# A four-stage graph kernel on eight cores: new head, loads in pieces, last steps per tile, and plain fp32 scores for the last graph

## The chip, the cores and the metric

One Trainium2 chip, all 8 cores, one program per core and no traffic between cores. Each core computes 4 of 32 graphs. The time of a run is that of the slowest core, in device microseconds; a kernel is told by the median of its runs.

## The reference

Each graph has 256 nodes with 128 features `x` and a weighted 256 x 256 adjacency `adj`. Four layers follow one another, each as `x = layernorm(x + layer(x, adj))`:

- front: a gate between `norm * (adj @ (norm * x @ theta))` (norm is the degree to the power -0.5) and `x @ W_h`, then elu;
- gin: `relu(((1 + eps) x + adj @ x) W1 + b1) W2 + b2`;
- gru: a 1-wide and a 17-wide convolution along the nodes, a neighbour sum weighted by `exp(-distance)`, and a GRU cell over both;
- attention: 8 heads of 16 features, `softmax(q k / 4 + adj * W_e, masked)`, times the values, times `W_o`.

Inputs, outputs and all sums are fp32.

## The kernel before, in words

Nothing is scheduled by a compiler: every engine's instruction list is written out by hand as calls such as `conv2_hi_hi(1, 0)` (graph 1, half 0) or `shift(2, 5)` (graph 2, head 5), each engine runs its list in order, and semaphores (`ready[...]`, `loaded[...]`) join them. The four graphs overlap like a pipeline: while graph 0 is in attention, graph 1 is in the gru layer, and so on. A node axis of 256 is two tiles (`t`) of 128.

**Loads.** SP issues all loads in one queue, in the order written at L272 to L284: the first third of `w0` (`w0_hom`, 64 KB), `xT` and `adj` of graph 0, then `adjT`, the rest of `w0`, small constants, `x`, then graph 1, the layer constants, graph 2, and so on. `degree(g)` on ACT (L420) sums the rows of `adj` and needs nothing else; POOL's `degree_norm(g)` (L331) makes the norm of it.

**Filler.** `keep_busy(n)` (L1224) is n matmuls of zeros that PE runs where it would otherwise wait. They read `c1_hi`, which DVE's `clear()` (L774) zeroes, and wait for the semaphore `zeros` that its first memset raises:

```python
            def clear():
                dve.memset(c1_hi[:].bitcast(F32), 0.0).then_inc(ready["zeros"], 1)
            def keep_busy(count):
                pe.wait_ge(ready["zeros"], 1)
            def masks(n):
                dve.wait_ge(loaded["adj"][n], 16)
```

`masks(n)` (L822) makes the attention mask of graph n, and stands where graph n's attention is near.

**Precision.** Most large products are made of rounded parts: `w_hi`, `w_lo`, `x_hi`, `x_lo`, each a one-pass matmul (fp32r), three per product. ACT makes the high part by a copy, DVE the low part by a subtraction. The gin layer, the values, the weighted sums and the output projection are plain fp32 matmuls, which appear in the trace as two records each. In attention, `keys(a)` and `queries(a)` project the normalised features (`x3T`) into 8 heads of 32 rows each, of which 16 hold the high and 16 the low part of q; ACT's `round_keys`, `round_queries` and DVE's `split_keys`, `split_queries` (L974, L979) make the parts. `scores(a, pair)` (L1435) multiplies two heads at a time, each in a 32-row strip of the array.

**Attention.** Per head: `scores` on PE, `shift` on DVE (adds mask or edge bias, finds the row minimum), `exponentials` on ACT (two of 128 x 256), `turn_weights` on PE (four transposes), `keep_turned` on ACT or DVE, and per four heads `weigh` on PE (L1474). The last graph's heads use edge biases that POOL makes, and more banks.

**End.** After the last `weigh`, one chain for the whole graph: `keep_sums` (ACT), `turn_sums` (PE), `divide` (DVE), `turn_o` (PE), `keep_oT` (ACT), `project` (PE), `finish_sum` (DVE), `layer_norm(3, 3)` (POOL), `finish_norm` (DVE), and the store of 128 KB.

## Time and profile before

| | |
|---|---|
| median of 3 runs | 151.4 us (151.37 to 151.88) |
| the profiled execution | 151.47 us, span of its slowest core (core 6) 149.7 us |
| spans of the 8 cores | 148.2 to 149.7 us |
| busy, core 6 | PE 136.2 us (91%), DVE 114.8 (77%), ACT 107.2 (72%), POOL 53.9 (36%) |
| chain that ended last, by engine | PE 75%, DVE 10%, ACT 7%, issue 5% |
| loads | 6.18 MB read, all in the first 24 us |

The span runs from the first to the last instruction of a core; the 1.8 us between it and the execution's time lie outside of what the engines show. The busy line shares are averages over stages: a head of some 34 us, a middle in which PE hardly stops, and an end in which several engines wait for one another. Rows below give a start, a duration, engine, line and operation; "xN" is a number of records merged into one row, and a bracket at the end is the idle time of that engine before it and what ended it.

### The profile page before, as it was taken

The page shows a single profiled execution, that of the slowest core. Times are in us where ns is not written, and L with a number is a line of the kernel's source. Part 1 is how long each engine was busy: PE and PEld are TensorE (multiplying, and loading weights), DVE is VectorE, ACT ScalarE, POOL GpSimd, SP SyncE. Part 2 cuts the span into 40 slices and gives each one's busy share as a digit, 9 for nine tenths or more (in the row PEclk, how much of TensorE's full clock was granted, in tenths as well). Part 3 has the DMA queues.
Part 4 walks back from the last instruction along what each step waited for, and adds up shares of the span by engine and source line. Part 5 has one row for each costly group of instructions (what it writes and reads, how often), then busy time and mean ns, then how long its engine had stood idle before and what let it go on. Part 6 is the DMA issues. An engine that isn't in the chain of part 4 may idle for free.

```text
span 149.7 us, 3290 instructions; the slowest of 8 cores (148.2 to 149.7 us)
## 1 busy us (share of the span) xinstructions
PE 136.2 (91%) x1111; PEld 119.1 (80%) x1111; DVE 114.8 (77%) x386; ACT 107.2 (72%) x252; POOL 53.9 (36%) x84
## 2 busy tenths in 40 slices
PE   6999799999999999999999999999999688988640
PEld 6998788999899988897997899999797475666330
DVE  5019768999789987997666788986888999998431
ACT  3233397883464779999896999998799896699110
POOL 0052553794724000212283001240051699940102
PEclk9999999999999999999999999999999999999965
DMA  2899993000000000000000000000100000000100
GB/s 47 228 292 320 317 319 135 0 2 4 0 0 0 4 0 0 2 2 4 0 0 4 0 2 0 7 0 0 38 2 0 0 0 31 10 0 2 39 0 35
DMA packets 3761, 6.91 MB, mean 46 GB/s; under 512 B 416, under 2 KB 2336, under 8 KB 3616
## 3 DMA queue, kind: packets, MB, share of 16 engines
q1 hardware_dynamic: 3744, 6.70, 14.4%
q8 instruction: 9, 0.15, 0.4%
q14 instruction: 8, 0.07, 0.1%
HBM read 6.18 MB, written 0.52 MB: 45 GB/s over the span
## 4 chain that ended last, share of the span: by engine, by line
PE 75%; DVE 10%; ACT 7%; issue 5%; POOL 1%; POOLq 1%; DVEq 0%; ACTq 0%
PE layer_bank_b L1328 15%; PE turn_bank L1470 7%; PE layer_bank_c L1228 7%; PE score_bank L1450 5%; PE att_bank L1489 5%; ACT weights L558 3%; PE layer_bank_a L1359 2%; PE node_bank L1273 2%; PE node_bank L1283 2%; PE node_bank L1290 2%; DVE weights L998 2%; PE turn_bank L1257 2%; PE node_bank L1221 2%; ACT weightsT L566 2%; PE node_bank L1402 1%
## 5 line engine op out<-in xcount | busy, mean ns | idle before, releaser
L558 ACT ACTIVATE weights<-weights,lowest 128x256 f32<-128x256 f32 x64 | 28.1, 500 | 3.9 <-DVE lowest L998 3.9
L297 POOL TENSOR_SCALAR var_eps<-moments 128x2 f32<-128x2 f32 x16 | 4.8, 298 | 49.9 <-DVE moments L814 49.7
L1470 PE MATMUL turn_bank<-consts,weights 128*128 128x128 f32 x112 | 17.3, 277 | 2.8 <-ACT weightsT L566 2.2
L998 DVE CUSTOM_DVE_ANT_0 weights<-score_bank,mask 128x256 f32<-128x256 f32 x44 | 16.4, 419 | 4.0 <-PE score_bank L1450 2.4
L1470 PEld LDWEIGHTS turn_bank<-consts,weights 128*128 128x128 f32 x112 | 12.3, 140 | 5.3 <-issue 2.6
L550 ACT ACTIVATE score_bank<-adj_in,minus_we 128x512 f32<-128x512 f32 x22 | 15.0, 688 | 1.3 <-DVE k_lo L976 1.2
L1228 PE MATMUL layer_bank_c<-c_hi 128*128 128x256 f32 x78 | 13.1, 328 | 1.2 <-DVE c_hi L775 1.2
L566 ACT ACTIVATE weightsT<-turn_bank 128x512 f32<-128x512 f32 x20 | 11.8, 592 | 2.5 <-PE turn_bank L1470 2.4
L1228 PEld LDWEIGHTS layer_bank_c<-c_hi 128*128 128x128 f32 x78 | 11.9, 230 | 1.2 <-DVE c_hi L775 1.2
L299 POOL TENSOR_TENSOR rstd<-var_eps,minus_half 128x2 f32<-128x2 f32 x16 | 11.6, 728 | 1.3
L329 POOL TENSOR_TENSOR edge<-edge,mask 128x512 f32<-128x512 f32 x10 | 11.7, 1166 | 0.8
L326 POOL TENSOR_SCALAR edge<-adj_in,minus_we 128x512 f32<-128x512 f32 x10 | 7.0, 697 | 10.7 <-DVE mask L828 10.5
L1328 PE MATMUL layer_bank_b<-c_lo,conv_hi 128*128 128x256 f32 x68 | 9.6, 287 | 0.3 <-DVE c_lo L895 0.3
L1328 PE MATMUL layer_bank_b<-c_hi,conv_hi 128*128 128x256 f32 x68 | 9.8, 290 | 0.0
L1450 PE MATMUL score_bank<-k_hi,q_minus 32*128 32x256 f32 x56 | 8.7, 328 | 0.6 <-issue 0.6
L1328 PE MATMUL layer_bank_b<-c_hi,conv_lo 128*128 128x256 f32 x68 | 9.2, 284 | 0.0
L1328 PEld LDWEIGHTS layer_bank_b<-c_lo,conv_hi 128*128 128x128 f32 x68 | 8.6, 190 | 0.5 <-DVE c_lo L895 0.5
L1328 PEld LDWEIGHTS layer_bank_b<-c_hi,conv_hi 128*128 128x128 f32 x68 | 8.6, 189 | 0.4 <-issue 0.4
L1328 PEld LDWEIGHTS layer_bank_b<-c_hi,conv_lo 128*128 128x128 f32 x68 | 8.5, 189 | 0.0
L1489 PE MATMUL att_bank<-weightsT,v_one 128*32 128x256 f32 x128 | 8.4, 385 | 0.0
L1450 PEld LDWEIGHTS score_bank<-k_hi,q_minus 32*128 32x128 f32 x56 | 5.3, 182 | 3.7 <-issue 0.9
L358 POOL TENSOR_TENSOR n_plus_x<-nT,x2T 128x256 f32<-128x256 f32 x4 | 3.7, 914 | 11.9 <-ACT nT L517 11.9
(235 smaller groups left out, 393.1 us busy)
## 6 DMA issues: line engine op xcount, KB each, us to landing
weightsT<-in_conv SPq DMA_DIRECT2D x1, 1088.0 KB, 13.7
adj_in<-in_adj SPq DMA_DIRECT2D x4, 256.0 KB, 7.4
adjT_in<-in_adjT SPq DMA_DIRECT2D x4, 256.0 KB, 7.6
consts<-in_packed SPq DMA_DIRECT2D x1, 960.0 KB, 11.4
consts<-in_packed SPq DMA_DIRECT2D x1, 576.0 KB, 8.1
xT_in<-in_xT SPq DMA_DIRECT2D x4, 128.0 KB, 7.2
x_in<-in_x SPq DMA_DIRECT2D x4, 128.0 KB, 7.1
out<-result SPq DMA_DIRECT2D x4, 128.0 KB, 2.1
```

The lines of the kernel that those rows point to most:

```text
L299: pool.tensor_tensor(dst, shifted, minus_half[:], ALU.pow).then_inc(dst_ready, 1)
L326: pool.tensor_scalar(edge[:, place], adj_in[:, a].rearrange("p t m -> p (t m)"), minus_we[:, h:h + 1], 1.0, ALU.mult, ALU.mult).then_inc(r ...
L329: pool.tensor_tensor(edge[:, place], edge[:, place], mask[:, a % 2], ALU.add).then_inc(ready["edge"], 1)
L550: act.activation(score_bank(a, h)[:], adj_in[:, a].rearrange("p t m -> p (t m)"), ACT.Copy, scale=minus_we[:, h:h + 1]).then_inc(ready["se ...
L558: act.activation(cols, cols, ACT.Exp, bias=lowest[:, h, t:t + 1], scale=-1.0).then_inc(ready["weight"], 1)
L566: act.activation(weightsT[:, h], turn_bank(a, h)[:], ACT.Copy).then_inc(ready["weightT_act"], 1)
L998: dve.tensor_tensor_reduce(out=weights[:, h % GH, cols], in0=score_bank(a, h)[:, cols], in1=bias[:, cols], scale=1.0, scalar=HUGE, op0=ALU ...
L1228: pe.matmul(lc[:, 0:N], c1_hi[:, 0:P], c1_hi[:, 0:N], start=True, stop=True)
L1328: last = pe.matmul(lb[:, 0:N], w[:, k * D:(k + 1) * D], c[:, k:k + N], start=w is conv2_hi and c is c1_hi and k == 0, stop=w is conv2_lo a ...
L1450: last = pe.matmul(score_bank(a, h)[:, t * N:(t + 1) * N], q_minus[rows, group, t * P:(t + 1) * P], k[rows, group], start=not seeded and k ...
L1470: last = pe.transpose(turn_bank(a, h)[:, k * N + t * P:k * N + (t + 1) * P], weights[:, h % GH, t * N + k * P:t * N + (k + 1) * P], const( ...
L1489: last = pe.matmul(att[rows:rows + ROWS, group * N:(group + 1) * N], v_one[:, k, h], weightsT[:, h, k * N:(k + 1) * N], start=k == 0, stop ...
```

## The change

1. **Loads.** `adj` of graph 0 is issued by ACT, ahead of everything else of ACT's; SP's list starts with `xT` of graph 0 and the whole of `w0` in one piece (192 KB). The layer constants and the constants for the split products come in five pieces (`gin_const`, `msg_const`, `conv1_const`, `gru_const`, `head_const`), and `w_hi` is rounded in three pieces.
2. **Head.** The order of the first calls changes on every engine. On DVE `masks(0)` moves from the 32nd call to the first, ahead of `clear()`. On PE the filler goes from 18 + 22 + 21 + 4 + 7 + 6 to 26 + 10 + 7 + 2 + 3 + 5 + 4 matmuls, and the first 26 stand ahead of both projections of graph 0. On ACT `degree(1)` stands ahead of `front_exp(0)`.
3. **Middle.** Calls are in another order, none added or dropped.
4. **Plain fp32 for graph 3.** Its keys, queries and scores are plain matmuls; ACT copies q and k once, scaled, into `xT_in`, and the rounding and splitting of `x3T`, q and k falls away for it.
5. **End.** The last graph's closing steps run per group or per 128-node tile, in different banks, with the store in two of 64 KB.

```diff
+PLAIN = (3,)
-            load_consts(0, D, "w0_hom")
             load("xT", xT_in[:, 0], xT[0], 0)
-            load_adj(0)
+            load_consts(0, START["bt_row"], "w0")
             load_adjT(0)
-            load_consts(D, START["ident"], "w0_het")
-            load_consts(START["ident"], LAYER_START, "front_const")
+            load_consts(START["bt_row"], LAYER_START, "front_const")
             load_x(0)
...
             def degree(g):
+                if g == 0:
+                    act.dma_start(adj_in[:, 0], adj[0].rearrange("p (t m) -> p t m", t=T)).then_inc(loaded["adj"][0], 16)
                 act.wait_ge(loaded["adj"][g], 16)
...
             def keep_x3T(a):
                 act.wait_ge(ready["x3_pT"], a + 1)
-                act.activation(x3T_hi[:], node[:, N:2 * N], ACT.Copy).then_inc(ready["x3T_hi"], 1)
+                if a not in PLAIN:
+                    act.activation(x3T_hi[:], node[:, N:2 * N], ACT.Copy).then_inc(ready["x3T_hi"], 1)
...
             def round_keys(a):
                 act.wait_ge(ready["k_p"], a + 1)
+                if a in PLAIN:
+                    act.activation(xT_in[:, 2:4], score[1][:].rearrange("p (g n) -> p g n", g=2), ACT.Copy, scale=HD ** -0.5).then_inc(ready["k_lo"], 1)
+                    return
...
             def project_heads(a, dst, w, name):
+                if a in PLAIN:
+                    for g in range(2):
+                        last = pe.matmul(dst[:, g * N:(g + 1) * N], const(w, g * P, P), x3T[:], start=True, stop=True)
+                    last.then_inc(ready[name], 1)
+                    return
...
+                if a in PLAIN:
+                    for t in range(T):
+                        for h in both:
+                            rows, group = slice(ROWS * (h % GH), ROWS * (h % GH) + HD), h // GH
+                            last = pe.matmul(score_bank(a, h)[:, t * N:(t + 1) * N], xT_in[rows, group, t * P:(t + 1) * P],
+                                             xT_in[rows, 2 + group], start=not seeded, stop=True,
+                                             tile_position=(ROWS * (h % GH), 0), skip_group_check=seeded)
+                            if t == T - 1:
+                                last.then_inc(ready["score_p"], 1)
+                    return
...
+            masks(0)
             clear()
             gate_bias_row(0)
             front_mix(0)
...
-            keep_busy(18)
+            keep_busy(26)
             project_hom(0)
-            keep_busy(22)
             project_het(0)
             front_aggregate(0)
+            keep_busy(10)
             project_het(1)
             project_hom(1)
-            keep_busy(21)
+            keep_busy(7)
             front_aggregate(1)
+            keep_busy(2)
             gin_aggregate(0)
...
             weigh(3, 0)
             weigh(3, 1)
-            turn_sums(3)
-            turn_o(3)
-            project(3)
+            turn_last_sums(0)
+            turn_last_sums(1)
+            last_turn_o(0)
+            last_turn_o(1)
+            last_project_o(0)
+            last_project_o(1)
```

Three places show what moves; a bracket names the semaphores that a row waits for.

**The start of DVE.** Names: `c_hi` is `c1_hi`, which PE's filler reads; `mask` is graph 0's attention mask. Before:

```order
L755 UNCONDITIONAL_BRANCH [waits barrier_Pool_Activation_PE_DVE_SP_release]
L775 MEMSET c_hi 128x272
L776 MEMSET c_lo 128x272
L777 MEMSET v_one 128x512
L778 MEMSET v_one 128x16 [waits setup_chain_ready]
```

And of the change:

```order
L810 UNCONDITIONAL_BRANCH [waits barrier_Pool_Activation_PE_DVE_SP_release]
L883 TENSOR_SCALAR mask<-adj_in 128x512 [waits adj0_loaded]
L830 MEMSET c_hi 128x272
L831 MEMSET c_lo 128x272
L832 MEMSET v_one 128x512
L833 MEMSET v_one 128x16 [waits setup_chain_ready]
```

The mask, with its wait for the adjacency of graph 0, now stands between the start and the memset that raises `zeros`.

**The start of PE.** The `layer_bank_c` rows are filler, the others the projections (`xT_in`) and the aggregation (`hom_in`) of graph 0. Before:

```order
L1228 MATMUL layer_bank_c<-c_hi 128x256 [waits zeros_ready]
L1228 MATMUL layer_bank_c<-c_hi 128x256 x17
L1236 MATMUL score_bank<-consts,xT_in 128x128 [waits xT0_loaded,w0_hom_ready]
L1236 MATMUL score_bank<-consts,xT_in 128x128
L1228 MATMUL layer_bank_c<-c_hi 128x256 [waits zeros_ready]
L1228 MATMUL layer_bank_c<-c_hi 128x256 x21
L1246 MATMUL score_bank<-consts,xT_in 128x256 [waits xT0_loaded,w0_het_ready]
L1246 MATMUL score_bank<-consts,xT_in 128x256
L1257 MATMUL turn_bank<-hom_in,adjT_in 128x128 [waits hom_in_ready,adjT0_loaded]
```

And of the change:

```order
L1308 MATMUL layer_bank_c<-c_hi 128x256 [waits zeros_ready]
L1308 MATMUL layer_bank_c<-c_hi 128x256 x25
L1316 MATMUL score_bank<-consts,xT_in 128x128 [waits xT0_loaded,w0_ready]
L1316 MATMUL score_bank<-consts,xT_in 128x128
L1326 MATMUL score_bank<-consts,xT_in 128x256 [waits xT0_loaded,w0_ready]
L1326 MATMUL score_bank<-consts,xT_in 128x256
L1337 MATMUL turn_bank<-hom_in,adjT_in 128x128 [waits hom_in_ready,adjT0_loaded]
```

The 22 fillers between the two projections are gone, and 8 more stand ahead of both.

**ACT, where graph 2's last exponentials meet graph 3's first.** `weights` are exponentials, `weightsT` kept transposes. Before, from graph 3's features on:

```order
L521 ACTIVATE x3T_hi<-node_bank 128x256 [waits x3_pT_ready]
L522 ACTIVATE x3T<-node_bank 128x256
L558 ACTIVATE weights<-weights,lowest 128x256 [waits shifted_ready] x2
L566 ACTIVATE weightsT<-turn_bank 128x512 [waits pv_ready,turned_p_ready]
L558 ACTIVATE weights<-weights,lowest 128x256 [waits shifted_ready] x4
L538 ACTIVATE q_round<-node_bank 128x512 [waits q_p_ready]
L534 ACTIVATE k_hi<-score_bank 128x512 [waits k_p_ready]
L566 ACTIVATE weightsT<-turn_bank 128x512 [waits pv_ready,turned_p_ready]
```

And of the change:

```order
L557 ACTIVATE x3T<-node_bank 128x256 [waits x3_pT_ready]
L600 ACTIVATE weights<-weights,lowest 128x256 [waits shifted_ready] x2
L608 ACTIVATE weightsT<-turn_bank 128x512 [waits pv_ready,turned_p_ready]
L600 ACTIVATE weights<-weights,lowest 128x256 [waits shifted_ready] x4
L578 ACTIVATE xT_in<-node_bank 128x512 [waits score_p_ready,q_p_ready]
L608 ACTIVATE weightsT<-turn_bank 128x512 [waits pv_ready,turned_p_ready]
L570 ACTIVATE xT_in<-score_bank 128x512 [waits k_p_ready]
```

The queries' copy keeps its place, the keys' copy comes one kept transpose later, and one rounding falls away.

## Rows read from the trace of the kernel before

**Rows 1.** Busy by stretch, core 6: us, then busy us (records) PE, PEld, DVE, ACT, POOL, PEclk, DMA share, GB/s.

```profile
90.00:100.00 10.00, 10.00 (x91) 9.46 (x90) 8.81 (x31) 9.50 (x24) 2.29 (x4) 1.00 0.01 2
...
120.00:125.00 5.00, 4.76 (x38) 3.92 (x38) 4.87 (x17) 4.76 (x13) 4.56 (x7) 1.00 0.00 0
```

**Rows 2.** Timeline of the head, core 6: start us, duration us, engine, line, operation.

```profile
0.72 1.28 ACT L424 ACT_TABLE_LOAD   x1 [0.72 <-PEq L1774]
...
0.85 0.28 DVE L775 MEMSET c_hi<- 128x272 f32 x1 [0.85 <-PEq L1774]
...
1.19 4.21 PE L1228 MATMUL layer_bank_c<-c_hi 128*128 128x256 f32 x18 [1.19 <-DVE c_hi L775]
...
1.63 0.42 SPq L252 DMA_DIRECT2D adj_in<-in_adj  x1
...
5.20 1.05 PE L1236 MATMUL score_bank<-consts,xT_in 128*128 128x128 f32 x4
...
5.91 3.28 PE L1228 MATMUL layer_bank_c<-c_hi 128*128 128x256 f32 x22
6.16 0.42 ACT L424 ACTIVATE adj_copy<-adj_in 128x256 bf16<-128x256 f32 x1 [4.15 <-DMA adj_in<-in_adj]
...
9.03 1.02 PE L1246 MATMUL score_bank<-consts,xT_in 128*128 128x256 f32 x4
...
9.89 1.05 PE L1257 MATMUL turn_bank<-hom_in,adjT_in 128*128 128x128 f32 x8
```

**Rows 3.** The same timeline on core 0 (two rows), then core 5 (one row).

```profile
4.68 0.60 PE L1236 MATMUL score_bank<-consts,xT_in 128*128 128x128 f32 x4
5.04 2.87 PE L1228 MATMUL layer_bank_c<-c_hi 128*128 128x256 f32 x22
...
6.38 0.42 ACT L424 ACTIVATE adj_copy<-adj_in 128x256 bf16<-128x256 f32 x1 [4.37 <-DMA adj_in<-in_adj]
```

**Rows 4.** DMA issues: what, queue, size, us from issue to landing.

```profile
consts<-in_packed SPq DMA_DIRECT2D x1, 64.0 KB, 2.4
```

**Rows 5.** Timeline of core 6, from the first layer norm to the convolution, and the mask.

```profile
14.26 0.71 POOL L299 TENSOR_TENSOR norm<-deg_eps,minus_half 128x2 f32<-128x2 f32 x1
...
26.50 0.61 PE L1236 MATMUL score_bank<-consts,xT_in 128*128 128x128 f32 x4
...
30.37 1.19 PE L1328 MATMUL layer_bank_b<-c_hi,conv_hi 128*128 128x256 f32 x8
...
33.80 2.30 PE L1328 MATMUL layer_bank_b<-c_lo,conv_hi 128*128 128x256 f32 x17 [0.26 <-DVE c_lo L895]
...
40.87 0.42 DVE L828 TENSOR_SCALAR mask<-adj_in 128x512 bf16<-128x512 f32 x1
```

**Rows 6.** Timeline of core 6, the entry of graph 3 into attention.

```profile
122.81 1.69 ACT L558 ACTIVATE weights<-weights,lowest 128x256 f32<-128x256 f32 x4
...
125.89 0.73 DVE L983 SCALAR_TENSOR_TENSOR q_minus<-q_round,consts,node_bank 128x512 fp32r<-128x512 f32 x1
...
127.33 0.38 PE L1450 MATMUL score_bank<-k_hi,q_minus 32*128 32x256 f32 x2 [0.56 <-issue]
...
128.16 0.42 DVE L998 CUSTOM_DVE_ANT_0 weights<-score_bank,edge 128x256 f32<-128x256 f32 x1 [0.34 <-issue]
...
128.63 1.71 ACT L558 ACTIVATE weights<-weights,lowest 128x256 f32<-128x256 f32 x4 [2.67 <-DVE lowest L998]
```

**Rows 7.** Timeline of core 6, from the last exponentials to the last result.

```profile
134.88 0.37 ACT L530 ACTIVATE v_one<-node_bank 128x256 f32<-128x256 f32 x1
...
138.23 2.02 PE L1489 MATMUL att_bank<-weightsT,v_one 128*32 128x256 f32 x32
...
140.31 0.60 ACT L571 ACTIVATE oT<-att_bank 128x512 f32<-128x512 f32 x1 [2.11 <-PE att_bank L1489]
...
143.33 1.22 PE L1507 MATMUL att_bank<-consts,oT_all 128*128 128x128 f32 x4 [0.47 <-ACT oT_all L575]
...
146.97 0.60 DVE L819 TENSOR_SCALAR result<-y,moments,rstd 128x128 f32<-128x128 f32 x2 [1.15 <-POOL rstd L299]
```

More of the change, by code:

```diff
@@ L208, in freed, with group_bank @@
             return T * (HEADS * a + 2 * pair - (2 if a == BATCH - 1 else 0))
+        last_sums, last_turn, last_project = (la, lc), (turned, lb), (score[0], score[1])
+        def group_bank(a, group):
+            return node if a == BATCH - 1 and group == 1 else att
         def turn_bank(a, h):
@@ L582, in _ @@
             front_gate(0)
+            degree(1)
             front_exp(0)
-            degree(1)
             front_hom(1)
@@ L618, in _ @@
             conv1_out(1)
+            seed(0, 0)
             squares(1)
@@ L714, in _ @@
             reset_gate(3)
-            exponentials(2, 0)
+            exponentials(2, 1)
             candidate(3)
@@ L802, in split_weights @@
             def split_weights(part):
-                dve.wait_ge(ready["w_hi"], 1)
+                dve.wait_ge(ready["w_hi"], part + 1)
                 cols = SPLIT_COLUMNS[part]
@@ L1445, in scores @@
                     wait(pe, "shifted", freed(a, pair))
+                if a in PLAIN:
+                    for t in range(T):
+                        for h in both:
[5 more added lines that the diff above has]
+                                last.then_inc(ready["score_p"], 1)
+                    return
                 for t in range(T):
@@ L1488, in weigh, with turn_last_sums, last_turn_o, last_project_o @@
                         rows = ROWS * (h % GH)
-                        last = pe.matmul(att[rows:rows + ROWS, group * N:(group + 1) * N], v_one[:, k, h],
+                        last = pe.matmul(group_bank(a, group)[rows:rows + ROWS, group * N:(group + 1) * N], v_one[:, k, h],
                                          weightsT[:, h, k * N:(k + 1) * N], start=k == 0, stop=k == T - 1)
                 last.then_inc(ready["pv"], 1)
+            def turn_last_sums(t):
+                pe.wait_ge(ready["oT"], BATCH + 1)
+                for g in range(2):
+                    last = pe.transpose(last_sums[t][:, g * P:(g + 1) * P], oT[:, g, t * P:(t + 1) * P], const("ident"))
+                last.then_inc(ready["o_p"], 1)
+            def last_turn_o(t):
+                pe.wait_ge(ready["o"], BATCH + t)
+                pe.transpose(last_turn[t][:, 0:P], o[:, t], const("ident")).then_inc(ready["o_pT"], 1)
+            def last_project_o(t):
+                pe.wait_ge(ready["oT_all"], BATCH + t)
+                pe.matmul(last_project[t][:, 0:D], oT_all[:, t * P:(t + 1) * P], const("wo"), start=True, stop=True).then_inc(ready["wo_p"], 1)
             def turn_sums(e):
```

403 lines of the change are left out of this document (231 added, 172 removed).

## The prediction

> **What bounds the kernel now.** I read the busy times by stretch first. From about 34 to 115 us PE has no idle time, while DVE and ACT have some [rows 1]; the same calls run there after the change, so whatever the head gains or loses reaches the end one for one. Then the timelines of the two ends. In the head PE's rows are largely filler, and the real work hangs on a chain: adjacency landed, degree, norm, `hom_in`, first aggregation at 9.89 [rows 2]. In the end, from 115 us on, ACT and DVE are as full as PE [rows 1], and after the last `weigh` only one engine works at a time [rows 7]. So there are three sums: head, entry of graph 3, closing chain. The time of the profiled execution, 151.47, is the base; the median of the runs shown is 0.07 below it.
>
> **Head: the filler starts late.** Today PE's filler starts at 1.19, right after the memset at 0.85, and has run its slow part while the loads arrive [rows 2]. In the change the memset stands behind the mask of graph 0, and the mask waits for the adjacency. So PE does nothing until the load has landed, and then has 26 fillers ahead of its first real matmul.
>
> *Landing.* The adjacency is issued at 1.63 and ACT starts on it at 6.16, 4.5 us later; on core 5 at 6.38 [rows 2, 3]. Now ACT issues it at about 0.7, where its table load stands today. With the same 4.5 us it lands at 5.2. With SP's first load as measure, 64 KB in 2.4 us [rows 4], plus some 0.9 us for 192 KB more and the shared engines, it lands at 4.0. I take 4.8, nearer to the first since both loads of SP still compete; the bounds are 4.0 and today's 6.2. A page speaks against this gain: the Trainium skill (DMA: Bandwidth & Descriptors, Issuing engines are not separate DMA queues) says that loads issued from different engines run on the same DMA engines and interleave, so that only issue time is saved. By it the landing is 5.2 and the total 0.4 higher than my sum; no row of before has a second queue to show it.
>
> *Mask and memset.* The mask takes 0.42 [rows 5], the memset to PE's first matmul 0.34 [rows 2]: PE starts 0.74 after the landing, at 5.55.
>
> *26 fillers.* The first 18 took 4.0 us from start to start of what follows, 0.22 each: the low level, 1.2 GHz. The next 22 took 3.12 [rows 2]; at 0.117 each (22 would be 2.57) that leaves 0.55, so some 5 more were slow, and the clock rose 5.9 us after PE began. On core 0 it rose after 2.9: 18 fillers in 3.49 [rows 3]. With 5.9 all 26 are slow, 5.8 us; with 2.9 half of them, 4.4. The slowest core counts, so 5.8. Then `project_hom` 0.4 and `project_het` 0.86, from 9.03 to 9.89 [rows 2]; norm and `hom_in` are long there. The first aggregation starts at 5.55 + 5.8 + 1.26 = 12.6 in place of 9.89: **+2.7**.
>
> *What is given back by the convolution.* POOL's norm of graph 1 ran at 14.26 in front of the first layer norm [rows 5]; since ACT's `degree(1)` now comes before `front_exp(0)`, it is out of the way: -0.5. `project_hom(3)` (0.44 to the next row's start) moves ahead of the turn of graph 0 into a wait, from its 26.50 [rows 5]: -0.4. Against it, ACT's first split of weights and `degree(2)` stand before `hidden(0)`: +0.1 to +0.3. Together -0.8, with `conv2` at 30.37 + 1.9. There PE waited about 0.4 for `c_lo` (9 one-pass matmuls at 0.119 after the row at 30.37 and four plain ones end near 33.4, the next starts at 33.80 [rows 5]) and about 0.2 for the neighbour sum; the new order puts all of `conv2_hi_hi` and the gin step elsewhere around these waits: -0.6. The later calls find their loads long landed, since PE is later and the pieces come earlier; I cost the pieces and the split of `w_hi` at nothing, behind the loads' lead of several us. Head: +2.7 - 0.8 - 0.6 = **+1.3**. Bounds: landing 4.0 and clock up 2.9 us after the start give -0.9; landing 6.2 with the waits of 0.6 kept give +3.3.
>
> **Middle.** Same work, other order, PE full: 0, and half a us either way.
>
> **Entry of graph 3: -1.0.** Before, q and k wait for two splits on DVE (0.73 and about as much), the first of which starts at 125.89, late; scores start at 127.33, the first shift at 128.16, the first exponential at 128.63 after 2.67 idle on ACT [rows 6]. The splits, `x3T_hi` and `x3T_lo` fall away. ACT copies q after graph 2's last exponential (124.5 [rows 6]), keeps a transpose (0.6), copies k (0.6): scores at about 126.6. A plain 256-column matmul is two records and takes 0.43 (0.86 for two, from 9.03 to 9.89 [rows 2]), a one-pass one 0.12. Keys and queries: 4 x 0.43 = 1.7 in place of 12 x 0.12 = 1.4. Scores of a head: 2 x 0.43 in place of 4 x 0.12, so +0.4 for heads side by side; that plain matmuls in strips do run side by side is shown by `weigh`, 32 records in 2.0 us [rows 7]. The first shift then starts about 1.1 after the scores, at 127.7: -0.5. From there ACT is full until the last exponential, so this carries. The copy `v_one` (0.37) moves from in front of the last exponentials to behind them, beside PE's transpose and DVE's copy [rows 7]: -0.4. The new order makes ACT do one more pair of graph 2's exponentials before 115: -0.2 to -0.8. The slower scores of pairs 2 and 3 take back +0.2. Bounds +0.5 (strips one after the other, 4 heads 3.4 us) and -2.0.
>
> **Closing chain: -1.4.** From `weigh`'s end at 140.25 to the last result at 147.57 are 7.3 us [rows 7]. Per tile: the copy of the sums covers one group, 256 columns at about 0.4 (as `v_one`) for 512 at 0.6 [rows 7] (-0.2); transposes, division, `turn_o` and its copy on half the width save 0.1 to 0.3 each (-0.7 together) and the second tile follows some 0.4 behind the first; `project` is 2 records ahead of the first sum in place of 4 in 1.22 (-0.5, less 0.3 for the second tile). On DVE the second tile's sum, statistics and moments stand behind the first's; POOL's two small operations per tile, about 1.0 us of which the power is 0.71 [rows 5], stand one behind the other, so the second root waits some 0.2; the result row is one op, -0.3. Store of 64 KB for 128: -0.1. Sum -1.4, bounds -0.8 and -1.9.
>
> **Sum.** 151.47 + 1.3 + 0 - 1.0 - 1.4 = 150.4.
>
> **Rivals.** *(A) The forecast:* the late filler eats half of what the end gains. Its own range is 149.6 to 151.4. Chance 0.45.
>
> *(B) Slower: the load that opens the filler comes no earlier.* If the two queues share the engines so that the adjacency lands at 6.2 as today, PE's first real matmul comes at 12.7 and the aggregation at 14.0, and if PE's waits around `conv2` stay, the head costs 3.3: 151.47 + 3.3 - 2.4 = 152.4. It decides from a head of +3.2 on, an aggregation after about 13.7. For it: today's landings of up to 6.38 [rows 3]. Against: 0.9 us earlier issue. Chance 0.18.
>
> *(C) Faster: the hold costs little.* Landing 4.4, clock up 4.4 us after the start: aggregation at 11.5, head +0.2: 149.3. For it: core 0's early clock. Against: the slowest of eight cores must have it. Chance 0.22.
>
> *(D) The end's gain goes to PE.* Plain scores run strip after strip, or the ACT stretch fills with the reordered copies: entry 0 to +0.5 in place of -1.0: 151.4 to 151.9. For it: only column strips in plain fp32 are shown, not row strips. Chance 0.15. (That `clear()` might not hold PE is no rival: the wait on `zeros` is in both orders.)
>
> **How the numbers follow.** A measurement of this kernel can tell about 0.5%, 0.76 us, from no change: faster is below 150.6, slower above 152.2. (A) lies 0.6 faster, 0.4 same; (C) is all faster; (D) 0.9 same, 0.1 slower; (B) 0.75 slower, 0.25 same. Faster 0.49, same 0.36, slower 0.15. The range 148.8 to 152.5 reaches from the better half of (C) to all but the worst of (B).
>
> **What would show it.** On every core PE's first matmul starts 0.7 to 0.8 us after ACT's first row on the adjacency, at 5 to 6 us and not at 1.2, and the first aggregation at 11.5 to 13.5. `conv2` of graph 0 starts 1 to 3 us after 30.37, with no wait of PE inside its 51 matmuls. Graph 3's scores are two records per tile and head, and ACT's idle time before its first exponential falls from 2.67 to about 2. From the end of `weigh` to the last result are under 6.2 us. The prediction is wrong if PE starts at 1.2; if the first aggregation is at 13 or later and the kernel is still clearly faster, the middle is not the one-for-one carrier I take it for; if scores take over 1.5 us for four heads, (D) is right.

## The result, and the profile after

The change made the kernel slower. Its median was 153.61 us, that of the kernel before on the same chip 151.64; the ratio is 1.0129, with a 95% interval of 1.0095 to 1.0164. The forecast was 150.4, with a range up to 152.5. Medians are over all executions of a kernel; ratios and intervals leave out the slow ones, in which one half of the chip took over 1% longer than the other at a lower clock, or the whole took over 1.5% more than the fastest of that kernel.

The spans and granted clocks of the eight cores show that one core did not share the loss:

```profile
core 0: 151.6 us, clock 0.976
core 1: 151.5 us, clock 0.967
core 2: 151.1 us, clock 0.967
core 3: 151.1 us, clock 0.975
core 4: 148.6 us, clock 0.990
core 5: 151.8 us, clock 0.976
core 6: 150.9 us, clock 0.975
core 7: 151.7 us, clock 0.966
```

PE's timeline of the head on core 5, the slowest (to be read against [rows 2]):

```profile
5.89 5.82 PE L1308 MATMUL layer_bank_c<-c_hi 128*128 128x256 f32 x26 [5.89 <-DVE c_hi L830]
11.55 0.61 PE L1316 MATMUL score_bank<-consts,xT_in 128*128 128x128 f32 x4
11.99 1.03 PE L1326 MATMUL score_bank<-consts,xT_in 128*128 128x256 f32 x4
13.03 1.13 PE L1337 MATMUL turn_bank<-hom_in,adjT_in 128*128 128x128 f32 x8
```

DVE's timeline there:

```profile
5.12 0.43 DVE L883 TENSOR_SCALAR mask<-adj_in 128x512 bf16<-128x512 f32 x1 [5.12 <-DMA adj_in<-in_adj]
5.55 0.28 DVE L830 MEMSET c_hi<- 128x272 f32 x1
```

So the hold is as forecast: adjacency at 5.12, mask, memset, PE 0.77 later, 26 fillers in 5.7 us, first aggregation at 13.03 instead of 9.89.

PE's timeline ahead of graph 3, on core 5 (answers to [rows 6]):

```profile
120.25 0.66 PE L1570 MATMUL turn_bank<-consts,weights 128*128 128x128 f32 x4
122.39 0.66 PE L1570 MATMUL turn_bank<-consts,weights 128*128 128x128 f32 x4 [1.48 <-ACT weights L600]
...
124.65 1.91 PE L1492 MATMUL node_bank<-x3T,consts 128*128 128x256 f32 x4
126.35 1.06 PE L1570 MATMUL turn_bank<-consts,weights 128*128 128x128 f32 x4
127.21 1.18 PE L1492 MATMUL score_bank<-x3T,consts 128*128 128x256 f32 x4
```

The row at 122.39 is `turn_weights(2, 3)`. The wait of 1.48 us ahead of it is for ScalarE's exponentials of graph 2, head 3. Before, the same 1.5 us of idle time stood as three waits, 0.29, 0.43 and 0.78, ahead of `turn_weights(2, 1)`, `(2, 2)` and `(2, 3)` (core 6):

```profile
117.11 0.63 PE L1470 MATMUL turn_bank<-consts,weights 128*128 128x128 f32 x4 [0.29 <-ACT weightsT L566]
...
118.61 0.63 PE L1470 MATMUL turn_bank<-consts,weights 128*128 128x128 f32 x4 [0.43 <-DVE weightsT L1007]
120.02 0.63 PE L1470 MATMUL turn_bank<-consts,weights 128*128 128x128 f32 x4 [0.78 <-ACT weightsT L566]
```

The busy time by stretch shows what came behind the wait of 1.48. The columns are the stretch and its length, then busy us (records) of PE, PEld, DVE, ACT and POOL, then PEclk, the share of DMA and GB/s. First core 5:

```profile
120.00:122.00 2.00, 0.91 (x7) 0.52 (x5) 1.93 (x11) 1.25 (x4) 1.82 (x3) 1.00 0.00 0
122.00:124.00 2.00, 1.61 (x15) 1.28 (x16) 1.68 (x6) 1.83 (x6) 1.92 (x3) 1.00 0.00 0
124.00:126.00 2.00, 2.00 (x8) 1.72 (x9) 1.47 (x8) 1.59 (x5) 1.73 (x4) 0.52 0.00 0
126.00:128.00 2.00, 2.00 (x9) 1.72 (x8) 0.55 (x1) 1.56 (x4) 1.92 (x3) 0.62 0.00 0
```

Then core 4, where the same wait stands at 119.13 to 120.61:

```profile
120.00:122.00 2.00, 1.40 (x14) 1.17 (x14) 1.90 (x7) 1.83 (x6) 1.92 (x3) 1.00 0.00 0
122.00:124.00 2.00, 2.00 (x16) 1.56 (x13) 1.47 (x8) 1.89 (x5) 1.73 (x4) 1.00 0.00 0
124.00:126.00 2.00, 1.99 (x18) 1.29 (x20) 1.79 (x3) 1.76 (x5) 1.92 (x3) 1.00 0.00 0
```

On seven cores the granted clock falls to 0.50 (1.2 GHz) behind the wait and stays there for about 3 to 7 us, with PE fully busy; on core 4 it stays at 1.00. In the profiled execution of the kernel before, no core falls below 1.00 from 110 to 130 us.

Scores and first exponential of graph 3 on core 5, then the closing chain (answers to [rows 6, 7]):

```profile
130.43 0.48 PE L1540 MATMUL score_bank<-xT_in 16*128 16x256 f32 x2
...
131.69 0.42 DVE L1055 CUSTOM_DVE_ANT_0 weights<-score_bank,edge 128x256 f32<-128x256 f32 x1 [0.46 <-PE layer_bank_c L1540]
...
132.16 1.31 ACT L600 ACTIVATE weights<-weights,lowest 128x256 f32<-128x256 f32 x3 [2.12 <-DVE lowest L1055]
...
142.02 1.07 PE L1590 MATMUL att_bank<-weightsT,v_one 128*32 128x256 f32 x16
142.97 1.07 PE L1590 MATMUL node_bank<-weightsT,v_one 128*32 128x256 f32 x16
...
149.53 0.34 DVE L1096 TENSOR_SCALAR result<-y,moments,rstd 128x128 f32<-128x128 f32 x1 [0.51 <-POOL rstd L368]
```

The way from one mark to the next, in us, worked out from such rows. The last column is the kernel of `e3_both`, told below, on its slowest core:

| from one mark to the next | before, core 6 | after, core 5 | after, core 4 | both edits, core 4 |
|---|---|---|---|---|
| start to first aggregation | 9.89 | 13.03 | 11.26 | 8.45 |
| to `weigh(1, 1)` | 103.05 | 102.12 | 102.11 | 102.11 |
| to `turn_weights(2, 3)` | 7.08 | 7.24 | 7.24 | 7.23 |
| to the first exponential of graph 3 | 8.61 | 9.77 | 8.30 | 8.31 |
| to the last `weigh` (its first row) | 9.60 | 9.86 | 9.87 | 9.86 |
| to the end of the last result | 9.34 | 7.85 | 7.85 | 7.86 |
| sum | 147.57 | 149.87 | 146.63 | 143.82 |

Two lines carry the loss: 3.14 in the first and 1.16 in the fourth. A core whose clock holds takes 8.3 there.

### The profile page after: what moved, and what is told of

It reads as the page before. It is cut to its first block, busy times and chain, and to the rows that moved or that the text cites. A ratio compares the mean times of both kernels' runs of the same rounds, so it can differ in the third digit from the quotient of the medians.

```text
span 151.8 us, 3249 instructions; the slowest of 8 cores (148.6 to 151.8 us)
## 1 busy us (share of the span) xinstructions
PE 136.3 (90%) x1086; PEld 117.6 (77%) x1086; DVE 111.8 (74%) x386; ACT 107.8 (71%) x255; POOL 54.6 (36%) x86
## 4 chain that ended last, share of the span: by engine, by line
PE 71%; ACT 5%; DVE 4%; issue 2%; POOL 1%; POOLq 0%; DVEq 0%
PE layer_bank_b L1410 16%; PE turn_bank L1570 9%; PE score_bank L1550 5%; PE att_bank L1590 4%; ACT weights L600 3%; PE node_bank L1370 3%; PE layer_bank_a L1441 2%; PE node_bank L1363 2%; PE node_bank L1301 2%; PE score_bank L1540 1%; PE node_bank L1353 1%; PE layer_bank_a L1398 1%; DVE x L874 1%; PE node_bank L1486 1%; PE node_bank L1492 1%
## 5 line engine op out<-in xcount | busy, mean ns | idle before, releaser
L1570 PE MATMUL turn_bank<-consts,weights 128*128 128x128 f32 x112 | 18.2, 287 | 2.4 <-ACT weights L600 2.3
L1570 PEld LDWEIGHTS turn_bank<-consts,weights 128*128 128x128 f32 x112 | 13.0, 145 | 6.0 <-issue 2.9
L1308 PE MATMUL layer_bank_c<-c_hi 128*128 128x256 f32 x57 | 11.0, 352 | 5.9 <-DVE c_hi L830 5.9
L320 POOL TENSOR_SCALAR var_eps<-moments 128x2 f32<-128x2 f32 x15 | 3.7, 245 | 32.9 <-DVE moments L869 32.6
L1308 PEld LDWEIGHTS layer_bank_c<-c_hi 128*128 128x128 f32 x57 | 9.7, 253 | 5.9 <-DVE c_hi L830 5.9
L322 POOL TENSOR_TENSOR rstd<-var_eps,minus_half 128x2 f32<-128x2 f32 x15 | 10.7, 711 | 1.2
L1410 PE MATMUL layer_bank_b<-c_hi,conv_hi 128*128 128x256 f32 x68 | 9.3, 288 | 0.0
L466 ACT ACTIVATE hom_in<-score_bank,norm 128x128 f32<-128x128 f32 x8 | 2.5, 365 | 8.6 <-PE score_bank L1316 6.8
L382 POOL TENSOR_TENSOR x_b<-x,consts 128x256 f32<-128x256 f32 x4 | 3.1, 782 | 13.9 <-DVE x L874 13.9
L1550 PE MATMUL score_bank<-k_hi,q_minus 32*128 32x256 f32 x48 | 7.4, 328 | 0.2 <-ACT score_bank L592 0.2
```

Source lines behind the costliest of these rows:

```text
L322: pool.tensor_tensor(dst, shifted, minus_half[:], ALU.pow).then_inc(dst_ready, 1)
L1308: pe.matmul(lc[:, 0:N], c1_hi[:, 0:P], c1_hi[:, 0:N], start=True, stop=True)
L1410: last = pe.matmul(lb[:, 0:N], w[:, k * D:(k + 1) * D], c[:, k:k + N], start=w is conv2_hi and c is c1_hi and k == 0, stop=w is conv2_lo a ...
L1550: last = pe.matmul(score_bank(a, h)[:, t * N:(t + 1) * N], q_minus[rows, group, t * P:(t + 1) * P], k[rows, group], start=not seeded and k ...
L1570: last = pe.transpose(turn_bank(a, h)[:, k * N + t * P:k * N + (t + 1) * P], weights[:, h % GH, t * N + k * P:t * N + (k + 1) * P], const( ...
```

## The experiments

The theory after the result had two causes: the **hold** (the filler stands behind the landing of the adjacency and the mask), and the **fall** (the new order gathers three short waits of PE into one, and half clock follows). Rivals: the loads and not the hold bound the head; plain fp32 itself, or something else of the change, lowers the clock. All times below are medians; a ratio is against the kernel before, on the same chip. "Fell" counts cores of the profiled execution whose granted clock dropped below 0.9 in the 5 us behind `turn_weights(2, 3)`. The runs g1 to g4 stand on a chip on which the kernel before took 152.0 us, those of e, f and h on two where it took 151.5 and 151.6; between them the ratios are the better measure.

| kernel | us | ratio (95%) | wait ahead of `turn_weights(2, 3)` | fell |
|---|---|---|---|---|
| after | 153.61 | 1.0129 (1.0095 to 1.0164) | 1.48 | 7 of 8 |
| e1_mask_back | 150.38 | 0.9921 (0.9903 to 0.9939) | 1.48 | 7 of 8 |
| e2_gap_filled | 152.09 | 1.0024 (1.0013 to 1.0035) | filled, 0.9 left | 0 |
| e3_both | 147.73 | 0.9744 (0.9727 to 0.9762) | filled, 0.9 left | 0 |
| e4_project_in_gap | 154.00 | 1.0180 (1.0151 to 1.0209) | 0.60 and 1.03 | 5 of 8 |
| f1_both_rounded | 147.47 | 0.9728 (0.9708 to 0.9748) | filled, 0.9 left | 0 |
| f2_both_old_tail | 149.48 | 0.9849 (0.9834 to 0.9865) | filled | 0 here |
| f3_both_adj_on_sync | 148.35 | 0.9831 (0.9759 to 0.9903) | filled | 0 |
| f4_before_mask_first | 157.07 | 1.0359 (1.0334 to 1.0383) | 0.29, 0.43 and 0.78, as before | 3 of 8 |
| g1_mask_back_old_order | 149.22 | 0.9825 (0.9740 to 0.9911) | 0.78, others of 0.61, 0.13 and 0.24 apart | 0 |
| g2_hold_short_filler | 150.30 | 0.9874 (0.9833 to 0.9916) | filled | 0 |
| g3_both_old_orders | 155.66 | 1.0236 (1.0177 to 1.0295) | as before, and filler | 0 |
| g4_filler_behind_wait | 150.97 | 0.9876 (0.9784 to 0.9968) | 1.48, filler behind it | 3 of 8 |
| h1_old_orders_and_loads | 151.74 | 0.9994 (0.9967 to 1.0022) | as before, and filler | 0 |
| h2_both_20_fillers | 148.53 | 0.9811 (0.9755 to 0.9868) | filled | 0 here |
| h3_two_fillers | 148.04 | 0.9763 (0.9747 to 0.9779) | 1.25 left | 0 |
| h4_before_one_wait | 153.09 | 1.0106 (1.0079 to 1.0133) | 1.48 | 5 of 8 |

### The two causes, one at a time and together

e1 takes the hold away:

```diff
-            masks(0)
             clear()
...
             split_nmpT(0)
+            masks(0)
             gin_norm(1)
```

> The changed kernel with VectorE's masks(0) back in its old place, so that its first memset, and with it TensorE's filler, waits for nothing. Theory (held head, and a clock that falls near 122 us because one wait of 1.48 us stands there): filler from 1.2 us, first aggregation at about 8.5 us (13.0 in the changed kernel, 9.9 before), of these 4.5 us some 2.5 to 3.5 stay to the end: 150.5 (150.0 to 151.2). The wait of about 1.5 us ahead of turn_weights(2, 3) is still there, and so is the half clock in the 5 us behind it on most cores. Rival 1 (the loads of the head bound it, not the filler): aggregation not before 11 us, 152.5 or more. Rival 2 (plain fp32 itself is what costs at the end): the same as the theory here, told apart by the other kernels.

Measured 150.38. The filler starts at 1.19, the first aggregation comes at 7.93 on the slowest core, and the fall is there as before. The core that it spared spans 145.4 us, the seven others 147.2 to 148.6. Busy time and clock on core 1, where the wait ends at 117.67 and the clock then stays at 0.50 beyond 124:

```profile
116.00:118.00 2.00, 0.52 (x5) 0.33 (x4) 1.93 (x10) 1.77 (x5) 1.92 (x3) 0.98 0.00 0
...
122.00:124.00 2.00, 2.00 (x9) 1.62 (x8) 0.19 (x1) 1.92 (x5) 1.92 (x3) 0.50 0.00 0
124.00:126.00 2.00, 2.00 (x16) 1.45 (x18) 1.33 (x3) 0.34 (x1) 1.92 (x3) 0.81 0.00 0
```

e2 leaves the hold and fills the wait:

```diff
             turn_weights(2, 2)
+            keep_busy(5)
             turn_weights(2, 3)
```

> The changed kernel with five filler multiplies (about 1.1 us) in TensorE's wait of 1.48 us ahead of turn_weights(2, 3), nothing else. Theory (the clock falls because of that one long wait): granted clock 1.00 from 118 to 130 us on all or nearly all cores, first scores of graph 3 at about 128.2 instead of 130.4, and 151.4 (151.0 to 152.0). Rival 2 (the plain products of graph 3 or the load of the moment bring the half clock, whatever stands ahead of them): clock 0.5 there as before, 153.6. Rival 3 (the held head does all of the loss, the clock nothing): clock 1.00 but 153 or more.

Measured 152.09: clock 1.00 on all eight cores from 118 to 130 us, and the rival that the plain products bring the half clock is out, since they are all still there. The gain, 1.6 us by the ratios, is less than the 2.2 expected. The core whose adjacency landed last set the time in both kernels (landings at 5.12 and 5.22), and on that core the fall had cost 9.77 - 8.30 = 1.5. Without the fall the span follows the landing: PE starts between 4.49 us (core 6, span 148.5) and 5.99 us (core 7, span 150.4).

e3 has both edits. 

> Both edits: masks(0) back in its old place, five filler multiplies ahead of turn_weights(2, 3). Theory: the two gains add, 3.1 + 2.2 off 153.6: 148.3 (147.8 to 149.2), faster than the kernel before by about 2%. If only the head counts: 150.5. If only the clock counts: 151.4.

Measured 147.73, 2.6% under the kernel before, and the spans of the cores of the profiled execution are within 0.6 us of each other (145.2 to 145.8). PE on core 4:

```profile
115.65 0.65 PE L1570 MATMUL turn_bank<-consts,weights 128*128 128x128 f32 x4
116.06 0.84 PE L1308 MATMUL layer_bank_c<-c_hi 128*128 128x256 f32 x5
117.79 0.65 PE L1570 MATMUL turn_bank<-consts,weights 128*128 128x128 f32 x4 [0.88 <-ACT weights L600]
```

Counted from e3 by the ratios, the hold alone costs 4.2 us (e2) and the fall alone 2.7 (e1). Together they cost 5.8 and not 6.9: from the first aggregation to the end of the span the changed kernel's core 5, which landed last and set the time, took 138.8 us, core 4, whose clock held, 137.3, and cores 1, 2 and 7, which landed earlier, 140.2 to 140.4. The fall's price of some 3 us on those was in part hidden behind the later landing of core 5.

### Is it the one long wait?

e4 moves `project(1)` from ahead of `turn_weights(2, 2)` to behind it.

```diff
-            project(1)
             turn_weights(2, 2)
+            project(1)
             turn_weights(2, 3)
```

> The changed kernel with TensorE's project(1) (0.7 us) moved from ahead of turn_weights(2, 2) to behind it, into the 1.48 us wait; no instruction added. Theory (the length of the one wait without a pause brings the fall; before, the same 1.5 us stood in three waits of 0.29, 0.43 and 0.78): the wait comes apart in two of about 0.5 and 0.9, the clock stays 1.00 on most cores, 151.5 (151.0 to 152.5). If the sum of the idle time in the stretch counts and not its longest piece: the clock falls as it did, 153.5.

Measured 154.00, a miss. The wait did come apart into 0.60 and 1.03, but `project(1)` came later, and with it, behind DVE's sum and norm, two further waits of 0.25 and 0.24; the idle time of the stretch rose to 2.1 us, and five cores fell. On core 6:

```profile
119.70 0.66 PE L1570 MATMUL turn_bank<-consts,weights 128*128 128x128 f32 x4 [0.60 <-ACT weights L600]
120.19 0.61 PE L1623 MATMUL att_bank<-consts,oT_all 128*128 128x128 f32 x4
121.83 0.66 PE L1570 MATMUL turn_bank<-consts,weights 128*128 128x128 f32 x4 [1.03 <-ACT weights L600]
122.74 0.44 PE L1301 MATMUL node_bank<-consts,x 128*128 128x128 f32 x2 [0.25 <-DVE x L874]
```

So a single wait of 1.48 is not needed for a fall. The time is near that of the expectation's own rival, by which the sum of the idle time counts (153.5).

g1 takes e1 and puts the calls around the wait in the order of before:

```diff
-            turn_weights(2, 1)
-            turn_o(1)
             scores(2, 2)
+            turn_o(1)
+            turn_weights(2, 1)
             project(1)
...
             exponentials(2, 2)
-            keep_turned(2, 2)
             exponentials(2, 3)
+            keep_turned(2, 2)
...
-            keep_turned(2, 1)
             shift(2, 4)
+            keep_turned(2, 1)
```

> The changed kernel with masks(0) in its old place, no filler ahead of turn_weights(2, 3), but the few calls around it in the order of before: TensorE scores(2, 2), turn_o(1), turn_weights(2, 1), project(1); ScalarE exponentials(2, 3) ahead of keep_turned(2, 2); VectorE shift(2, 4) ahead of keep_turned(2, 1). Theory (the new order gathered the waits of 0.29, 0.43 and 0.78 us of before into one of 1.48, and that one brings the half clock): three waits again, clock 1.00 from 112 to 126 us on all cores, 148.0 (147.6 to 148.7). Rival (not the order but something else of the change, its loads or its stretch ahead, lowers the clock): the clock falls on most cores as in the kernel with masks(0) alone put back, 150.4.

Measured 149.22 (interval wide), above the range expected and by the ratios 1.2 us slower than e3. The clock is 1.00 on all cores behind the waits: the fall hangs on the order of these calls, not on the loads or what lies ahead.

h4 is the test the other way round: the kernel before with only that order changed to the new one (the diff of g1 reversed, and ScalarE's `exponentials(2, 0)` and `(2, 1)` three or four calls earlier). 

> The kernel before with only the order of some calls ahead of graph 3 as in the change: TensorE turn_weights(2, 1) ahead of turn_o(1) and scores(2, 2); ScalarE exponentials(2, 0) and (2, 1) earlier and keep_turned(2, 2) ahead of exponentials(2, 3); VectorE keep_turned(2, 1) ahead of shift(2, 4). No head, no load, no plain fp32, no closing chain. Theory (this order gathers the waits into one of about 1.5 us and that brings the half clock): half clock in the 5 us behind it on most cores, 153.3 (152.5 to 154.0). Rival (something else of the change has to come with it): clock 1.00, 151.0 to 151.8.

Measured 153.09, ratio 1.0106. A wait of 1.48 on all eight cores, and five fall, with the products of graph 3 still rounded. PE and clock on core 7:

```profile
117.97 0.66 PE L1470 MATMUL turn_bank<-consts,weights 128*128 128x128 f32 x4
120.11 1.12 PE L1470 MATMUL turn_bank<-consts,weights 128*128 128x128 f32 x4 [1.48 <-ACT weights L558]
```

```profile
118.00:120.00 2.00, 0.63 (x5) 0.39 (x4) 1.93 (x10) 1.33 (x4) 1.82 (x2) 1.00 0.00 0
120.00:122.00 2.00, 1.89 (x10) 1.56 (x12) 1.41 (x6) 1.17 (x5) 1.85 (x3) 0.53 0.00 0
122.00:124.00 2.00, 2.00 (x14) 1.78 (x13) 1.49 (x8) 1.26 (x5) 1.71 (x4) 0.50 0.00 0
```

With this run the new order alone is shown to be enough for falls.

h3 is e1 with `keep_busy(2)` in the wait. 

> The changed kernel with masks(0) in its old place and two fillers (0.3 us) instead of five in the wait ahead of turn_weights(2, 3), of which about 1.2 us is left. If the fall is a matter of degree: it comes on fewer cores than the 7 of 8 without fillers, but on at least one, and as the slowest core sets the time, 149.5 to 150.4. If two are enough: 147.8 to 148.3, clock 1.00 on all cores.

Measured 148.04. Two fillers leave 1.25 us of the wait, and no core of the profile fell.

g4 is a control: e1 with the five fillers behind the wait.

```diff
             turn_weights(2, 3)
+            keep_busy(5)
             turn_x3(3)
```

> A control: the changed kernel with masks(0) in its old place and the same five fillers, but behind turn_weights(2, 3), so that the wait of 1.48 us ahead of it stays whole. Theory (what counts is that the wait is cut, not that there is more for TensorE to do): the clock falls on most cores as without them, and the fillers cost what they take at half clock or less, 150.9 (150.3 to 151.6). Rival (more activity anywhere near holds the clock): clock 1.00, 148.3.

Measured 150.97, the expected time, but not for the expected reason alone: the whole wait of 1.48 stands on the cores, yet only three fell, and the others span 146.5 to 146.8. The times of the falls say more. On these three the clock fell between 0.3 us ahead of the start of `turn_weights(2, 3)` and 0.2 us behind it, before the first of the fillers. Of the 19 falls without filler, 11 came 1.4 to 2.0 us behind that start, and g4 has none so late. So work behind the wait may count too, and the wait's length does not decide by itself. What exactly the chip weighs stays open. What is shown, for the stretch behind `turn_weights(2, 3)`: of 24 cores with the whole wait and no filler near it, 19 fell; of 8 with filler behind it 3; of 64 with filler in it, none; of 16 with the three waits of before, 3, all of them in f4 (below). The kernel's time is that of its slowest core, so that one fall in eight is enough.

There is a second place. On core 5 of h2, whose wait is filled, the clock fell 12 us behind `turn_weights(2, 3)`, from about 129.4 to 136.2, after a stretch of 2 us in which PE was busy for 1.29 (on e3's core 4 it was 1.30 there, and the clock held):

```profile
126.00:128.00 2.00, 1.29 (x12) 0.84 (x8) 2.00 (x13) 2.00 (x6) 1.92 (x3) 1.00 0.02 4
128.00:130.00 2.00, 2.00 (x15) 1.54 (x14) 1.46 (x6) 2.00 (x6) 1.92 (x3) 0.85 0.00 0
130.00:132.00 2.00, 2.00 (x11) 1.49 (x11) 1.46 (x8) 1.41 (x4) 0.04 (x1) 0.50 0.00 0
```

Core 7 of f2 shows the same from 129.8 on, and spans 150.2 us where the others span at most 147.4. A single core that is 1.4 to 3.2 us longer than all others, with a mean clock of 0.972 or less, stands in 11 of the 51 executions of the kernels that lose the first fall (3 of 10 in e2, 1 of 4 in e3, at 150.18 us, 3 of 10 in f2, one each in f3, g1, h2 and h3; none in f1 and g2). Only the two of h2 and f2 were traced. So filling one wait removes the fall behind it, not every fall, and one of e3's four executions took the time of e1.

### The hold

f4 is the kernel before with `masks(0)` ahead of `clear()`. 

> The kernel before with one line moved: masks(0) ahead of clear(). Nothing of the change is in it but the hold. Theory (everything TensorE has to do in the head, filler first, stands behind the landing of the adjacency): first multiply at 6.6 us instead of 1.2, first aggregation at about 15 us instead of 9.9, of these 5.4 us at least 4 stay: 155.5 to 157. Rival (the head has room, the hold is made good by waits that vanish): 152 to 153.5.

Measured 157.07, +5.4 us by the ratio. PE's first row starts at 6.16 to 7.02 us instead of 1.19. The hold alone, without anything else of the change, is carried to the end one for one: on the five cores whose clock held, 139.2 to 139.8 us follow the first aggregation, and 139.1 to 140.4 in the kernel before.

On cores 0, 3 and 6 the clock fell all the same, 1.5 us behind `turn_weights(2, 3)`, though the waits ahead of it are the three short ones of before. On core 6, where that row starts at 124.70:

```profile
124.00:126.00 2.00, 1.21 (x12) 1.00 (x14) 1.97 (x10) 1.77 (x5) 1.92 (x3) 1.00 0.00 0
126.00:128.00 2.00, 2.00 (x16) 1.85 (x13) 1.91 (x9) 1.56 (x5) 1.73 (x4) 0.56 0.00 0
```

So three short waits make a fall rarer than one long wait does, and do not rule it out. It adds little to f4's time: core 6 spans 155.1, and core 4, whose clock held, 154.9.

g2 is e2 with 12 fillers in front in place of 26. 

> The changed kernel with the wait filled by five fillers, masks(0) still ahead of clear(), but 12 fillers in front instead of 26. Theory (the hold costs because 5.8 us of filler stand behind it, not because the front chain itself is held): first multiply at 4.4 to 6.0 us as before, then 2.7 us of filler, first aggregation at 9.0 to 10 us instead of 11.0 to 13.0, 149.3 (148.7 to 150.0) against 152.1 with 26. Rival (the VectorE work of the front waits behind the hold as well, or the clock of a shorter filler falls in the head): 151 or more.

Measured 150.30: of the 4.2 us of the hold, about 2.3 (by the ratios) are the filler queued behind it. The first aggregation came at 9.26 to 11.06, up to a microsecond later than expected, and the expectation of 149.3 missed by one, of which about half is the slower chip.

h2 is e3 with 20 fillers in place of 26. 

> The kernel with both edits and 20 fillers at the front instead of 26. Theory (with masks(0) back the filler ends at 6.2 to 6.9 us and about as late as ScalarE's hom_in allows, so that 26 cost at most a little): first aggregation on the norm of the degrees at 7.6 to 8.3 us, 147.4 (147.0 to 147.8), with the clock of the head still 1.00. Rival (a wait in the head then lowers the clock): 148.5 or more.

Measured 148.53, inconclusive. Seven cores span 145.4 to 146.1, as in e3; on core 5 the clock fell at the second place told above, and its span of 148.1 was the time of the profiled execution. Six fillers fewer gained nothing.

### The other parts of the change

f1 is e3 with graph 3 from high and low parts again:

```diff
-PLAIN = (3,)
+PLAIN = ()
...
             keep_turned(2, 3)
+            split_x3T(3)
...
             finish_norm(1)
+            split_queries(3)
+            split_keys(3)
             keep_turned(2, 7)
```

> The kernel of the run with both edits (masks(0) in its old place, five fillers ahead of turn_weights(2, 3)), with graph 3's queries, keys and scores again from rounded high and low parts (PLAIN = (), and split_x3T(3), split_queries(3), split_keys(3) back on VectorE where they stood). What plain fp32 alone is worth. Theory (the prediction's step for the entry of graph 3 was right in kind once the clock holds: three VectorE steps fewer ahead of the first scores, plain products no dearer): 0.5 to 1.3 us slower than the 147.7 of both edits, 148.2 to 149.0. Rival (plain products cost as much as the splits save): within 0.3 us, 147.4 to 148.0.

Measured 147.47, outside the range of the theory, and the intervals overlap: the rival holds, plain fp32 is worth nothing here that the runs can tell. On core 2 the first exponential comes 8.47 behind `turn_weights(2, 3)` (8.31 in e3), but the last `weigh` 9.32 behind that (9.86 in e3).

f2 is e3 with the closing chain of before (`turn_sums(3)`, `divide(3)`, `finish_sum(3)`, `layer_norm(3, 3)` and so on over both tiles, one store). 

> The kernel with both edits, with the closing chain and the store of graph 3 again over the whole graph, as before. Theory (the tiled last steps give 1.4 us, the end of the last weigh to the last result 5.9 us against 7.3): 149.1 (148.8 to 149.5). Rival (the store in two pieces gives part of it back, the whole is worth under 0.8): 148.0 to 148.5.

Measured 149.48. The ratios put the closing chain's worth at 1.05%, 1.6 us.

f3 is e3 with `load_adj(0)` back on SyncE, behind xT of graph 0. 

> The kernel with both edits, with the adjacency of graph 0 again started by SyncE behind xT of graph 0, not by ScalarE. Theory: it lands at about 5.5 to 6.2 us instead of 3.9 to 5.1; without the hold little waits for it, the degree and norm end at about 8.2, the first aggregation moves from 8.45 to 8.9 to 9.3, and 147.7 becomes 148.1 (147.7 to 148.6). Rival (the queue matters as much as the place of masks(0)): 149.5 or more.

Measured 148.35, with a wide interval: 0.6 more, or nothing. The landing tells more: ScalarE's first row on the adjacency starts at 3.75 to 5.55 us with SyncE as issuer (mean 4.78) and at 4.07 to 4.93 in e3 (mean 4.53), against 5.34 to 6.38 in the kernel before. Most of the earlier landing (a mean of 5.89 before) therefore comes from the order of the loads on SyncE (64 KB of constants no longer ahead), not from ScalarE's queue. The 0.25 us between the two means is small: other kernels with e3's loads have means from 4.26 to 4.71.

g3 is e3 with the calls of all engines in the order of before up to the closing chain. 

> The kernel with both edits, with the loads, plain fp32 and closing chain of the change, but the calls of all four engines in the order of before up to the closing chain (its fillers too: 18, 22, 21 and so on), and five fillers ahead of turn_weights(2, 3). What the new order of the head and the middle is worth. Theory (middle 0, head: 40 fillers ahead of the first aggregation instead of 26): first aggregation at about 9.9 us instead of 8.45, 149.0 (148.3 to 149.8). Rival (the orders are worth nothing): 147.7. Rival (the orders of the middle are worth more than 1 us): 150 or more.

Measured 155.66, and confounded. In the old order ScalarE splits all constants ahead of `front_hom(2)`, and with the new order of loads they were not there yet (core 0):

```profile
27.44 0.63 ACT L445 ACTIVATE w_hi<-consts 128x512 fp32r<-128x512 f32 x1 [3.29 <-DMA consts<-in_packed]
27.98 0.61 ACT L466 ACTIVATE hom_in<-score_bank,norm 128x128 f32<-128x128 f32 x2
```

PE waited 5.47 us there, and on six of eight cores the clock then stood at 0.50 for 3 to 7 us, between 25 and 34 us. The new loads and the new calls are a pair.

h1 gives both back together: g3 with the loads in the order of before. 

> The kernel with both edits and all calls of the four engines up to the closing chain in the order of before, and now the loads in the order of before too (the adjacency of graph 0 still from ScalarE, the constants in pieces). Left of the change: that adjacency, plain fp32, the closing chain, and the five fillers ahead of turn_weights(2, 3). Theory (closing chain 1.6, adjacency 0.5, plain 0): 149.4 (148.9 to 150.0), so that new orders and loads together are worth 1.7 to the kernel with both edits. Rival (they are worth nothing): 147.7.

Measured 151.74, which none of the cases expected. The ten times lie in two groups, 150.1 to 151.0 and 151.6 to 152.1; the profiled one was 150.31. In the slower group one or two cores span 149.6 to 150.3 at a mean clock of about 0.99, so that no fall explains them; none of these was traced. Part of the time is a flaw of the edit: all 192 KB of `w0` stand ahead of xT, and PE waits 1.2 us for that at 6.54 (core 6). Even the faster group, less this 1.2, is 1.4 us above e3, and the median 4.0: new orders and loads are worth something between these, and how much of it lies in the head and how much in the middle was not told apart.

## Why the prediction was wrong, by its own steps

**Hold: right.** PE began 0.77 behind the landing (0.74 forecast), the 26 fillers took 5.66 (5.8), the aggregation came at 13.03 (12.6). Of the 0.4 that the aggregation came late, 0.3 is the landing of the slowest core, 5.12 for 4.8, and 0.2 the projections with what follows them, 1.48 for 1.26. As to the page weighed there (the Trainium skill, DMA: Bandwidth & Descriptors, Issuing engines are not separate DMA queues): its 5.2 fits core 5, but the eight landings are 3.93 to 5.12, and f3 shows why both readings were half right. The second issuer gained about 0.25 us, where it issued 0.44 us earlier (0.72 for 1.16), as that section lets one expect; the rest of the gain came from fewer bytes ahead. The term was +2.7 and is +3.1.

**Given back by the head's new order: mis-sized.** Forecast -0.8 and -0.6. The first held until `conv2` (32.73 after 30.37: 3.14 - 0.78), but from first aggregation to `weigh(1, 1)` only 0.93 is left of it all. The -0.6 is the term that failed: from `conv2` to `weigh(1, 1)` PE stood idle for only 0.37 us in the kernel before (core 6), and a new wait of 0.20 takes part of that back (core 5):

```profile
59.25 0.39 PE L1550 MATMUL score_bank<-k_hi,q_minus 32*128 32x256 f32 x2 [0.20 <-ACT score_bank L592]
```

The middle as a one-for-one carrier is right where the head is late: 102.11 or 102.12 on three cores whose first aggregations lie 4.6 us apart. It ends where the head is early: on e3's cores 0 and 3, with aggregations at 7.52 and 7.28, the same way takes 102.95 and 102.81, and the gain over core 4 is mostly gone again.

**Entry of graph 3: -1.0. This step failed**, in two ways.
- The forecast looked only at durations at full clock, and read the waits of PE ahead of graph 3 as harmless. Their new grouping and the half clock behind it cost 1.5 us on core 5 (9.77 for 8.30) and set the sign of the result: without it, e2 is within 0.5% of the kernel before. No rival had it. By its worst bound the entry was +0.5; it was +1.6 (0.16 + 1.16 + 0.26).
- Where the clock held, the entry gave +0.1 and not -1.0 (the third to fifth lines of the table, core 4). Without the splits the first scores started 0.58 earlier behind `turn_weights(2, 3)` (6.58 on core 2 of e3, 7.16 on core 2 of f1), but the first shift waits for all four heads, and comes 1.26 behind the start of plain scores and 0.84 behind that of rounded ones: 0.16 is left. The later scores then cost 0.54 (9.86 against 9.32; forecast +0.2), and the move of `v_one` with the order gave about 0.28 (9.60 against 9.32; forecast 0.4). Rival (D) had the size (0 to +0.5) with the wrong mechanism: row strips in plain fp32 do run side by side, 16 records for four heads in 1.1 us.

**Closing chain: right.** Forecast -1.4 (the terms that it lists add up to -1.3), measured -1.49 by the table and 1.6 by f2.

With the steps as measured, 3.14 - 0.93 + 1.6 - 1.49 = +2.3 on the profiled cores, of which the spans show 2.1 and the medians 2.0. Rival (B) had the sign, by a landing at 6.2 that did not come.

## What to carry to other kernels

A filler that warms an engine must depend on nothing that loads; what is put ahead of it on the engine that releases it costs its full wait, and makes the time follow the slowest landing of eight. When calls are reordered, list the waits of PE stretch by stretch before and after, not only their sum: with 1.5 us in three waits the clock fell on 3 of 16 cores, in one wait on 19 of 24, at 1.5 to 3 us each, and with two cheap multiplies inside the wait on none of 8. Look for the next such place too, since one core of eight is enough, and look at single executions: a median can hide it. A step taken out of a chain is worth only the distance to the next thing that is late there: name that thing, and price it, before counting the gain.

## What the runs showed of the hardware

The clock fell from 1.00 to 0.50 behind a wait of only 1.48 us, after 71.5 us (43.5 to 115) with PE busy for 71.3 of them. The Trainium skill (TensorE: Matmul & The Clock Gate, What's actually happening) has the clock follow how busy PE has been recently; the counts above agree with that. The price differs with the core: from `turn_weights(2, 3)` to `turn_weights(2, 6)` e3's core 4 takes 4.4 us (117.79 to 122.23), the changed kernel's core 5 5.9 (122.39 to 128.28), and core 1 of e1 7.4 (117.67 to 125.02). The same program on the same chip can show the fall on one core and not on another.
